# An audio tower on eight cores: Q and K in blocks of 128 rows, two heads' scores at once, another order in the MLP

## The chip, the cores and the metric

The kernel runs on the 8 cores of one Trainium2 chip. Each core takes one of the 8 samples and computes all of it; the cores share no data and never wait for each other. The metric is device microseconds of the slowest core. Every sample goes through the same instructions, so what differs between cores is when their first loads land and what clock TensorE is granted.

## What is computed

Per core a sample of 1024 tokens x 192 channels goes through three blocks (`L0_tok`, `L0_attn`, `L0_ffn` in the reference). The change touches the first and the third:

```python
# L0_tok: attention in 4 windows of 256 tokens, 12 heads of 16, queries pooled by 4
qkv = (x @ qkv_w.T + qkv_b).reshape(B, L, nw, 3, HEADS, HEAD_DIM)
...
q = q.reshape(B, HEADS, nw, Q_STRIDE, L // Q_STRIDE, HEAD_DIM).max(axis=3)
logits = jnp.einsum('bhwqd,bhwkd->bhwqk', q, k) * scale
attn = jax.nn.softmax(logits, axis=-1)
o = jnp.einsum('bhwqk,bhwkd->bhwqd', attn, v)
...
return o @ proj_w.T + proj_b
```

That leaves 256 tokens. The second block is a state-space layer (layer norm, input projection, convolution, scan written as matmuls over two chunks of 128 tokens, gate, output projection). The third is a nested mixture of experts: a router of 4 experts, ranks among the 256 tokens, a layer norm whose channels are cut by the expert chosen, one linear layer to 768 hidden rows (Gelu) and to Q, K and V of a second attention of 12 heads over the 256 tokens, and one linear layer back to 192 channels from both, gated.

Several products need more than one pass of TensorE's reduced fp32 format: a number is split into a high part (rounded) and a low part (the rest), and high x high, low x high and high x low are summed. 192 channels are kept as 128 rows and 64 rows; the 64 rows are doubled, with highs in rows 0 to 63 and lows in 64 to 127, so a projection costs 5 matmuls.

## The kernel before, in words

There is no loop over tiles that a compiler orders: five engines each have a queue written by hand, and semaphores tie them. The queues are the blocks `@block.sync` (SyncE, loads), `@block.tensor`, `@block.vector`, `@block.scalar` and `@block.gpsimd`. The order of lines in each is the order of the work, and an instruction that waits holds all behind it on its engine.

**Start.** SyncE loads x in two halves of 512 tokens, then columns of constants, V's weights, the triangles and the weights of later blocks (L320 to 339). ScalarE's queue loads Q's weights and then K's, 192 columns each, in rows of 768 bytes (L1214 to 1216). ScalarE rounds Q's weights and x (`wah`, `xah`, `xbhl`), VectorE makes their low parts (L841 to 850), GpSimd rounds K's weights and makes their low parts (L1417 to 1422), then V's, then splits the second block's weights (`win`) and the MLP's (`w1b`, `w1a`, L1456 and 1459).

**Projections** of Q and K go by halves of 96 rows (`HC`), 6 heads each: `project_q`, `project_k`, five matmuls of 512 columns per half and per 512 tokens, 8 halves in all. VectorE pools Q by 4 (`pool_q`, L865), adds the bias and scales (`scale_q`, L872); ScalarE masks the odd or even heads into `qmhl` (`high_q`, L1238) and VectorE makes the low part (`low_q`, L877). For K it is `high_k` (L1232) and `low_k` (L857).

**First attention.** A unit is 4 heads of one window, 12 units in all. `score_pair` (L426) issues two units: 12 matmuls, each over 32 rows of the array, the two units on different rows. `unit_max` (L892) gives the negated row maxima, `unit_exp` (L1257) the exponentials in two instructions, `turn` (L436) transposes them on TensorE, `unit_copy` (L901, L1268) moves them to SBUF by VectorE or ScalarE, `pv1` (L454) multiplies with V. `values` (L409 to 413) computes V for a window between units; `normalise1` divides by the row sums. The projection of the result starts at L518.

**Between.** The state-space block and the router are not touched, but for one wait: GpSimd adds the two halves of the MLP's second weights (`w2`, L1519) as soon as it is free. VectorE counts the chosen experts (`cnt`, L1163) and cuts the normalised channels (`yhat`, L1165) in that time.

**MLP and second attention.** `linear1` (L721) is five matmuls of 256 columns. The order is Q in two halves of 96 rows, K in two halves, 4 of the 6 blocks of hidden rows (`hidden3`, two blocks each), the scores of heads 0 and 1, the last two hidden blocks, V. ScalarE splits Q and K (L1386, L1390), then takes the three Gelus (L1395), loads the table of the exponential (L1397) and starts with the exponentials. The first two heads' scores are direct, 6 matmuls of 32 rows each on the same rows of the array (L760). For the other ten, 13 transfers of SyncE, ScalarE and GpSimd (L304, L308) stack the three pairs of parts to 96 rows, and a head's scores are 2 matmuls (L749). The loop over 12 heads issues the scores of head n + 2, some matmuls of the last linear layer (`output_mlp`, L783), and the transposes of head n; after heads 4 and 8 and at the end comes `pv3` (L772), four heads at once. VectorE normalises four heads in one go after heads 5 and 9 (L913 to 922).

PSUM has 8 banks. Names such as `SC1`, `TR1`, `VB`, `QB` say which bank serves what; a bank is written again only behind a wait for its last reader.

**Ballast.** TensorE's granted clock falls to half when it has been idle, so `keep_warm` (L390) issues matmuls without use in known gaps.

Of the kernel before, what the change touches and what calls it, by code (L numbers as in the profile page):

```python
# [49 lines left out]
HEADS = [2 * pair + e for j in range(GP) for pair in (j, j + GP) for e in range(2)]  # L50
# [18 lines left out]
def audio_tower(nc, xa_d, xb_d, wa_d, wb_d, cols_d, rows_d, wo_d, wina_d, winb_d, wout_d, wr_d, w1a_d, w1b_d,  # L69
                w2_d, tri_d, out):  # L70
    with ExitStack() as ctx:
# [14 lines left out]
        SC1, TR1, OB1 = (0, 1, 2, 5), (4, 3), (7, 6)  # L86
        VB = (7, 6, 7, 6)
        K1B, Q1B = (4, 3), (7, 6)
# [3 lines left out]
        QB, KB = (2, 4), (3, 0)  # L92
# [40 lines left out]
        def row(name):  # L133
# [3 lines left out]

        va = sb("va", [128, N // 128, H, 32])
# [41 lines left out]
            ("khl", [HC, 2, 2, N], F32R), ("qp", [HC, 2, 2, L // 2], F32), ("qmhl", [HC, 2, 2, 2, L], F32R),  # L180
# [4 lines left out]
         gx, gb, yah, yal, ybhl, ybc, q3m, k3m, qst3, kst3, rsum3) = phase([  # L185
# [9 lines left out]
            ("q3m", [HC, 2, 2, 2 * L], F32R), ("k3m", [HC, 2, 2, L], F32R), ("qst3", [SR, PAIRS, 2 * L], F32R),  # L195
            ("kst3", [SR, PAIRS, L], F32R),
# [24 lines left out]
        w_high, w_low, x_high, x_low = sem("w_high"), sem("w_low"), sem("x_high"), sem("x_low")  # L221
        wk_high, wk_low, warm = sem("wk_high"), sem("wk_low"), sem("warm")
        wv_high, wv_low = sem("wv_high"), sem("wv_low")
        bv_done = sem("bv_done")
        k_done, k_high, k_low = sem("k_done"), sem("k_high"), sem("k_low")
        q_done, q_pooled, q_scaled = sem("q_done"), sem("q_pooled"), sem("q_scaled")
# [32 lines left out]

        qk3_stacked = [sem(f"qk3_stacked{j}") for j in range(GP)]  # L260
        qk3_stacked_p = [sem(f"qk3_stacked_p{j}") for j in range(GP)]
# [14 lines left out]
        HALVES = [slice(k * ZX // 2, (k + 1) * ZX // 2) for k in range(2)]  # L276
        THIRDS = [slice(k * F1 // 3, (k + 1) * F1 // 3) for k in range(3)]
# [6 lines left out]
        DIRECT3 = 2  # L284
        Q_PARTS, K_PARTS = (0, 1, 0), (0, 0, 1)
# [4 lines left out]
        def score_bank(n):  # L290

            return SC1[n % 4] if n < U else SC[n % 3]
# [8 lines left out]

        def stack_q(eng, dst, src, r, j, signal, n=slice(None)):

            eng.dma_start(dst[32 * r:32 * r + 32, j:PAIRS:GP, n].bitcast(F32),  # L304
                          src[32 * j:32 * j + 32, Q_PARTS[r]].bitcast(F32)).then_inc(signal, 16)
# [13 lines left out]
        def _(sp):  # L319
# [43 lines left out]
            sp.wait_ge(stored, 16 * T2)  # L363


        QK3_STACKED, QK3_STACKED_P = (16 * 5, 16 * 4, 16 * 4), (16, 16 * 2, 16 * 2)

        @block.tensor
        def _(pe):
# [1251 lines left out]
```

## Time and profile before

| | |
|---|---|
| median of 3 runs, slowest core | 120.21 us (120.13 to 120.30) |
| the profiled execution, slowest core | 120.24 us |
| its span, core 4 | 118.4 us |
| spans of the eight cores | 114.8 to 118.4 us |
| TensorE matmul busy, core 4 | 102.6 us (87%) |
| TensorE weight loads busy | 74.2 us (63%) |
| VectorE busy | 75.9 us (64%) |
| ScalarE busy | 61.3 us (52%) |
| GpSimd busy | 53.2 us (45%) |
| moved by DMA | 8.88 MB, mean 75 GB/s |

The span runs from the first to the last instruction of a core; the execution's own time has 1.84 us more around it. The busy share of TensorE includes ballast, and matmuls overlap, so it is no measure of how much TensorE bounds. The chain of waits goes back from the last instruction, at each step to what released it. Engines are PE (TensorE), PEld (its weight loads), DVE (VectorE), ACT (ScalarE), POOL (GpSimd) and SP (SyncE); L436 is line 436 of the kernel.

### The profile page before, as it was taken

How to read it: one execution, taken by the hardware profiler on the slowest of the kernel's cores; microseconds unless marked ns; L12 is line 12 of the kernel's file. 1: busy time of each engine (PE TensorE's matmuls, PEld its weight loads, DVE VectorE, ACT ScalarE, POOL GpSimd, SP SyncE). 2: the span in 40 equal slices, each digit the busy share in tenths (PEclk: the TensorE clock that was granted, in tenths of full speed). 3: DMA queues.
4: the chain of work that ended last, by engine and by line, in shares of the span. 5: the costliest groups of instructions: out<-in, count | busy, mean ns of one | idle time of the engine just before them, and what ended most of it. 6: DMA issues, size and time to landing. Idle time of an engine off the chain costs nothing.

```text
span 118.4 us, 2476 instructions; the slowest of 8 cores (114.8 to 118.4 us)
## 1 busy us (share of the span) xinstructions
PE 102.6 (87%) x932; PEld 74.2 (63%) x935; DVE 75.9 (64%) x187; ACT 61.3 (52%) x137; POOL 53.2 (45%) x81
## 2 busy tenths in 40 slices
PE   5993799999899788979699898899699998979880
PEld 1341467687687667759675484553499986757460
DVE  0241976989981865866977946487553368595552
ACT  1533072973958490056978632600374499868400
POOL 8304969999991000250646002699009984000000
PEclk9999679999999999999999999999999999999999
DMA  2879999970500000000000000000007872000002
GB/s 87 158 166 309 253 218 320 427 229 7 116 6 3 3 6 0 0 0 6 0 0 3 0 6 0 0 0 0 0 6 166 221 165 48 0 0 6 0 0 66
DMA packets 4489, 8.88 MB, mean 75 GB/s; under 512 B 973, under 2 KB 2509, under 8 KB 4350
## 3 DMA queue, kind: packets, MB, share of 16 engines
q1 hardware_dynamic: 3486, 7.72, 24.4%
q10 hardware_dynamic: 800, 0.56, 2.2%
q0 software_dynamic: 192, 0.46, 1.6%
q8 instruction: 7, 0.11, 0.4%
q14 instruction: 4, 0.03, 0.1%
HBM read 6.42 MB, written 0.20 MB: 56 GB/s over the span
## 4 chain that ended last, share of the span: by engine, by line
PE 44%; DVE 25%; ACT 11%; DMA 7%; issue 6%; POOL 4%; ACTq 1%; DVEq 0%
DMA wb<-in_wb_dram 7%; PE ps L436 7%; PE ps L721 5%; ACT prob L1257 4%; DVE nmax L892 3%; DVE mix L1078 3%; DVE acc L1031 3%; PE ps L783 3%; PE ps L772 3%; PE ps L426 2%; PE ps L454 2%; PE ps L646 2%; PE ps L518 2%; DVE beats L1150 2%; PE ps L390 2%
## 5 line engine op out<-in xcount | busy, mean ns | idle before, releaser
L1257 ACT ACTIVATE prob<-ps,nmax 128x256 f32<-128x256 f32 x48 | 19.9, 485 | 6.2 <-DVE nmax L892 6.2
L892 DVE TENSOR_REDUCE nmax<-ps 128x2 f32<-128x512 f32 x24 | 15.7, 681 | 8.7 <-PE ps L749 3.5
L390 PE MATMUL ps<-onesb 128*128 128x512 bf16 (+1 forms) x62 | 16.4, 417 | 1.5 <-POOL onesb L1408 1.3
L436 PE MATMUL ps<-tri,prob 128*128 128x128 f32 x96 | 15.1, 282 | 1.5 <-ACT prob L1257 1.4
L436 PEld LDWEIGHTS ps<-tri,prob 128*128 128x128 f32 x96 | 10.5, 141 | 4.1 <-ACT prob L1257 2.8
L390 PEld LDWEIGHTS ps<-onesb 128*128 128x128 bf16 x65 | 6.5, 106 | 8.8 <-issue 3.0
L1475 POOL TENSOR_TENSOR rs<-vv,mhalf 128x2 f32<-128x2 f32 (+1 forms) x5 | 3.2, 647 | 7.4 <-DVE vv L970 7.3
L376 PE MATMUL ps<-xah,wah 128*96 128x512 f32 x8 | 3.8, 480 | 2.7 <-POOL wbl L1422 2.7
L454 PE MATMUL ps<-probT,va 128*32 128x64 f32 x192 | 5.2, 225 | 0.8 <-DVE probT L901 0.4
L426 PE MATMUL ps<-khl,qmhl 32*128 32x256 f32 x72 | 5.6, 292 | 0.0
L783 PE MATMUL ps<-w 128*128 128x192 f32 x24 | 5.3, 330 | 0.0
L1031 DVE SCALAR_TENSOR_TENSOR acc<-ps,cols,acc 128x253 f32<-128x253 f32 (+2 forms) x12 | 5.2, 476 | 0.1
L1491 POOL TENSOR_TENSOR a<-a,tri 128x768 f32<-128x768 f32 x2 | 2.9, 1468 | 5.2 <-DVE a L1052 5.2
L426 PEld LDWEIGHTS ps<-khl,qmhl 32*128 32x128 f32 x72 | 4.6, 184 | 1.1 <-issue 1.1
L1268 ACT ACTIVATE probT<-ps 128x512 f32<-128x512 f32 x8 | 4.9, 614 | 0.2 <-PE ps L436 0.2
L454 PEld LDWEIGHTS ps<-probT,va 128*32 128x32 f32 x192 | 3.2, 109 | 2.7 <-DVE probT L901 0.9
L749 PE MATMUL ps<-kst,qst 96*128 96x256 f32 x20 | 4.9, 326 | 0.0
L308 POOL DMA_DIRECT2D kst<-k3m x3 | 1.9, 626 | 5.9 <-ACT k3m L1390 5.9
L877 DVE SCALAR_TENSOR_TENSOR qmhl<-qp,cols,qmhl 96x256 fp32r<-96x256 f32 x4 | 3.5, 917 | 1.2 <-ACT qmhl L1238 1.2
L848 DVE TENSOR_TENSOR xal<-xa,xah 128x512 fp32r<-128x512 f32 x2 | 1.5, 732 | 4.3 <-ACT xah L1226 4.3
L1307 ACT ACTIVATE xnah<-ps,cols 128x256 fp32r<-128x256 f32 x1 | 0.6, 565 | 7.0 <-PE ps L532 7.0
L1519 POOL TENSOR_TENSOR w<-w 128x576 f32<-128x576 f32 x3 | 4.1, 1408 | 0.0
(266 smaller groups left out, 283.1 us busy)
## 6 DMA issues: line engine op xcount, KB each, us to landing
w<-in_w_dram SPq DMA_DIRECT2D x1, 1728.0 KB, 16.0
qst<-q3m SPq DMA_DIRECT2D x7, 128.0 KB, 3.3
w<-in_w1a_dram SPq DMA_DIRECT2D x1, 672.0 KB, 12.4
xa<-in_xa_dram SPq DMA_DIRECT2D x2, 256.0 KB, 5.2
rows<-in_rows_dram SPq DMA_DIRECT2D x1, 486.0 KB, 11.6
wina<-in_wina_dram SPq DMA_DIRECT2D x1, 451.0 KB, 7.9
winb<-in_winb_dram SPq DMA_DIRECT2D x2, 225.5 KB, 9.4
w<-in_w1b_dram SPq DMA_DIRECT2D x1, 341.2 KB
```

The source lines that it names most:

```text
L390: nc.tensor.matmul(ps[:, bank, 0:n], onesb[:, 0:128], onesb[:, 0:n], start=True, stop=True)
L426: last = nc.tensor.matmul(ps[:, score_bank(n), i * 256:(i + 1) * 256], qmhl[at, q, w // 2, i, mine], khl[at, k, i, w * KW:(w + 1) * KW], s ...
L436: last = nc.tensor.transpose(ps[:, turn_bank(n), kc * 256 + i * 128:kc * 256 + (i + 1) * 128], prob[:, n % 3, i * 256 + kc * 128:i * 256 + ...
L454: last = nc.tensor.matmul(ps[32 * j:32 * j + 32, OB1[w % 2], r * QW:(r + 1) * QW], va[:, 2 * w + kc, HEADS[4 * r + j], :], probT[:, n % 3, ...
L721: last = nc.tensor.matmul(o, w[:, at:at + m], y[:], start=(i == 0), stop=(i == len(PARTS1) - 1))
L749: last = nc.tensor.matmul(ps[:, SC[(U + n) % 3], i * 256:(i + 1) * 256], qst3[:, pair, e * L + i * 128:e * L + (i + 1) * 128], kst3[:, pai ...
L783: nc.tensor.matmul(ps[:, FB, t * C:(t + 1) * C], y2T[:, j, t * 128:(t + 1) * 128], w2[:, 0, j, :], start=False, stop=False)
L892: nc.vector.tensor_reduce(nmax[:, n % 4, :], ps[:, score_bank(n), :].rearrange("p (a n) -> p a n", a=2), AX.X, ALU.max, negate=True).then_ ...
L1031: nc.vector.scalar_tensor_tensor(acc[:, c, late:L], ps[:, XB[i], 0:L - late], col("cw", c * TAPS + k), acc[:, c, late:L], ALU.mult, ALU.ad ...
L1257: last = nc.scalar.activation(prob[:, n % 3, i * 256:(i + 1) * 256], ps[:, score_bank(n), i * 256:(i + 1) * 256], ACT.Exp, bias=nmax[:, n ...
L1268: nc.scalar.activation(probT[:, n % 3, :], ps[:, turn_bank(n), :], ACT.Copy).then_inc(pt_a, 1)
L1519: last = nc.gpsimd.tensor_tensor(w2[:, 0, j:j + 3], w2[:, 0, j:j + 3], w2[:, 1, j:j + 3], ALU.add)
```

## The change

Q and K of both attentions are projected in blocks of 128 rows: a block of Q's heads 0 to 7, one of K's heads 0 to 7, and one that holds the last 64 rows of both ("tail"). In the first attention that makes 6 projections of five matmuls in place of 8; in the MLP 3 in place of 4. The weights' columns are laid out in that order by the loads: six on ScalarE's queue, and eight in place of two for w1 on SyncE's.

```diff
-            for c, signal in ((slice(0, C), wq_in), (slice(C, 2 * C), wk_in)):
-                act.dma_start(wa[:, c], wa_d[:, c]).then_inc(signal, 16)
-                act.dma_start(wb[:, c], wb_d[:, c]).then_inc(signal, 16)
+            for c, src, signal in ((slice(0, 128), slice(0, 128), wq_in), (slice(128, 320), slice(C, 2 * C), wk_in),
+                                   (slice(320, 384), slice(128, C), wk_in)):
+                act.dma_start(wa[:, c], wa_d[:, src]).then_inc(signal, 16)
+                act.dma_start(wb[:, c], wb_d[:, src]).then_inc(signal, 16)
...
-            sp.dma_start(w1b, w1b_d).then_inc(w1b_in, 16)
-            sp.dma_start(w1a, w1a_d).then_inc(w1_in, 16)
+            for dst, src, signal in ((w1b, w1b_d, w1b_in), (w1a, w1a_d, w1_in)):
+                for at, of in W1_PIECES:
+                    sp.dma_start(dst[:, at], src[:, of]).then_inc(signal, 16)
```

GpSimd rounds 256 columns and then makes the low part of x's second half; VectorE makes the low parts of K's and the tail's weights. TensorE, first attention:

```diff
             pe.wait_ge(w_low, 2)
-            project_q((2, 3), 0, (0, 1))
+            project_first()
+            pe.wait_ge(wk_high, 2)
+            high_passes(KEYB[0], 0, KEY_COLS)
+            high_passes(TAILB[0], 0, TAIL_COLS)
             pe.wait_ge(wk_low, 2)
-            project_k(0, 0, 0)
-            project_k(1, 0, 1)
-            project_k(K1B[0], 1, 0)
-            pe.wait_ge(q_pooled, 2)
-            project_k(K1B[1], 1, 1)
+            low_passes(KEYB[0], 0, KEY_COLS)
+            low_passes(TAILB[0], 0, TAIL_COLS)
+            project(KEYB[1], 1, KEY_COLS)
+            project(TAILB[1], 1, TAIL_COLS)
             pe.wait_ge(q_low, 2)
             pe.wait_ge(k_low, 2)
             score_pair(0)
             score_pair(1)
-            project_q(Q1B, 1, (0,))
+            project(HEADB[1], 1, HEAD_COLS)
```

`high_passes` is three matmuls (high weights with high x, low x, and the doubled rows), `low_passes` two. `project_q(Q1B, 1, (1,))` behind the first `turn` goes. In `score_pair` the second half waits for the first:

```diff
                 for i in range(2):
+                    if i:
+                        pe.wait_ge(half_done, p + 1)
                     for q, k in ((0, 0), (1, 0), (0, 1)):
...
+                    if i == 0:
+                        last.then_inc(half_done, 1)
                 last.then_inc(s_done, 2)
```

`values(3)` goes to bank 0 and waits no more for a normalisation. VectorE's order (`bias_q` is one addition for both blocks, the scale moves into ScalarE's mask):

```diff
+            pool_q(0, 0)
...
+            pool_q(0, 1)
+            bias_q(0)
+            low_k(0, 0)
+            low_k(0, 1)
+            low_q(0, 0)
+            low_q(0, 1)
...
             low_k(1, 0)
             unit_max(0)
             unit_max(1)
+            low_k(1, 1)
+            pool_q(1, 1)
             unit_max(2)
-            low_k(1, 1)
+            unit_max(3)
             pool_q(1, 0)
-            unit_max(3)
-            pool_q(1, 1)
-            scale_q(1, 0)
-            scale_q(1, 1)
+            bias_q(1)
             low_q(1, 0)
             low_q(1, 1)
```

ScalarE's: `high_k(0, 0)`, `high_k(0, 1)`, `high_q(0)`, `high_k(1, 0)`, with `high_q(0)` third and no longer first. GpSimd, before the sums over w2:

```diff
             pool.wait_ge(w2_in, 16)
+            pool.wait_ge(yhat_ready, 1)
             for j in (0, 3, 6):
```

MLP and second attention, on TensorE:

```diff
+            linear1(ps[:, QB[0], 0:L], AT3[0], 128, True).then_inc(q3_done, 1)
+            linear1(ps[:, KB[0], 0:L], AT3[1], 128).then_inc(k3_done, 1)
...
+            for k in range(3):
+                hidden3(k)
...
+            pe.wait_ge(q3_low, 2)
+            pe.wait_ge(k3_low, 1)
+            scores3(0)
+            pe.wait_ge(gelu_done, 2)
...
             last.then_inc(v3_done, 1)
+            pe.wait_ge(gelu_done, 3)
+            linear1(ps[:, QB[1], 0:L], AT3[2], 128).then_inc(q3_done, 1)
...
             for n in range(U):
-                if n + 2 < U:
-                    if n >= 1:
-                        pe.wait_ge(exp_done, U + n)
-                    scores3(n + 2)
...
                 pe.wait_ge(exp_done, U + n + 1)
+                if n == 6:
+                    pe.wait_ge(q3_low, 4)
+                    pe.wait_ge(k3_low, 2)
+                if n % 2 == 0 and n + 2 < U:
+                    scores3(n + 2)
```

`scores3` now takes two heads that lie on different rows of the array, 12 direct matmuls of 32 rows in turn; all 13 stacking transfers go. ScalarE splits the tail of Q and K (three instructions, `high3(1)`) behind the exponentials of head 1, VectorE makes its low part (`low3(1)`, three instructions) behind the maximum of head 3. The normalisation of four heads is cut in three steps behind heads 5, 6, 7 and 9, 10, 11.

## Rows read from the trace of the kernel before

**Rows 1.** Spans and mean granted TensorE clock, by core

```profile
core 4: 118.4 us, clock 0.986
...
core 7: 117.0 us, clock 1.000
```

**Rows 2.** The chain that ended last, core 4: start us, us, piece

```profile
2.14 8.15 DMA wb<-in_wb_dram
...
85.89 4.45 PE ps L721 x36
90.35 1.61 PE ps L760 x12
...
96.84 0.24 PE ps L749 x2
```

**Rows 3.** Timeline, core 4, start: us, us long, engine, operation [idle before]

```profile
10.35 0.34 POOL L1417 CAST wah<-wa 128x192 fp32r<-128x192 f32 x1 [6.29 <-DMA wb<-in_wb_dram]
...
11.40 0.77 DVE L848 TENSOR_TENSOR xal<-xa,xah 128x512 fp32r<-128x512 f32 x1 [2.83 <-ACT xah L1226]
11.59 1.03 POOL L1422 TENSOR_TENSOR wbl<-wb,wbh 128x192 fp32r<-128x192 f32 x1
...
12.67 0.64 PE L376 MATMUL ps<-xah,wah 128*96 128x512 f32 x1 [2.65 <-POOL wbl L1422]
...
13.19 1.29 DVE L865 TENSOR_REDUCE qp<-ps 96x128 f32<-96x512 f32 x2
...
15.91 0.88 DVE L877 SCALAR_TENSOR_TENSOR qmhl<-qp,cols,qmhl 96x256 fp32r<-96x256 f32 x2 [0.64 <-ACT qmhl L1238]
...
16.88 1.41 DVE L857 SCALAR_TENSOR_TENSOR khl<-ps,cols,khl 96x512 fp32r<-96x512 f32 x2
...
19.02 1.69 PE L426 MATMUL ps<-khl,qmhl 32*128 32x256 f32 x24
...
20.04 1.89 DVE L892 TENSOR_REDUCE nmax<-ps 128x2 f32<-128x512 f32 x3 [0.60 <-PE ps L426]
```

**Rows 4.** Windows, core 4: length, busy us by engine, granted clock, DMA, GB/s

```profile
13.00:14.00 1.00, 1.00 (x4) 0.59 (x3) 0.97 (x3) 0.00 (x0) 1.00 (x3) 0.50 1.04 241
16.00:17.00 1.00, 1.00 (x5) 0.70 (x4) 0.91 (x3) 1.00 (x3) 0.44 (x1) 0.89 1.10 205
96.18:111.28 15.10, 13.23 (x113) 10.23 (x112) 11.35 (x22) 12.55 (x30) 2.89 (x6) 1.00 0.13 27
```

**Rows 5.** Timeline, core 4, first attention

```profile
22.07 1.55 ACT L1257 ACTIVATE prob<-ps,nmax 128x256 f32<-128x256 f32 x4
...
25.40 0.97 PE L426 MATMUL ps<-khl,qmhl 32*128 32x256 f32 x12
...
26.02 3.70 POOL L1459 TENSOR_TENSOR w1bl<-w,w1bh 65x448 fp32r<-65x448 f32 x3
26.09 2.63 DVE L877 SCALAR_TENSOR_TENSOR qmhl<-qp,cols,qmhl 96x256 fp32r<-96x256 f32 x2 [0.57 <-ACT qmhl L1238]
...
26.31 0.36 PE L409 MATMUL ps<-wah,xah 128*128 128x192 f32 x1
...
28.65 1.27 DVE L892 TENSOR_REDUCE nmax<-ps 128x2 f32<-128x512 f32 x2
...
39.55 0.35 PE L409 MATMUL ps<-wah,xah 128*128 128x192 f32 x1 [0.73 <-DVE otA L913]
...
46.54 2.22 PE L518 MATMUL ps<-wo,oT 128*128 128x192 f32 x12 [0.40 <-DVE oT L922]
```

**Rows 6.** Timeline, core 4, experts' choice

```profile
78.69 4.12 POOL L1519 TENSOR_TENSOR w<-w 128x576 f32<-128x576 f32 x3
...
81.81 1.03 DVE L1163 TENSOR_TENSOR cnt<-sel 128x2 f32<-128x2 f32 x1
...
83.03 0.15 DVE L1163 TENSOR_TENSOR cnt<-sel,cnt 128x2 f32<-128x2 f32 x1
```

**Rows 7.** Timeline, core 4, end of the loop of heads

```profile
111.28 1.07 PE L772 MATMUL ps<-dec,va 128*32 128x256 f32 x16 [0.36 <-ACT dec L1276]
```

More of the change, by code:

```diff
@@ L49 @@
 SCALE = float(D) ** -0.5
-HEADS = [2 * pair + e for j in range(GP) for pair in (j, j + GP) for e in range(2)]
+HEADS = [2 * pair + e for pair in (0, 1, 2, 3, 5, 4) for e in range(2)]
 EPS5, EPS6 = 1e-5, 1e-6
@@ new lines, in high_passes, with low_passes @@
+                pe.wait_ge(x_low1 if tb else x_low, 1)
+                nc.tensor.matmul(o, wh, xal[:, n], start=False, stop=False)
+                pe.wait_ge(x_low1 if tb else x_low, 2)
+                nc.tensor.matmul(o, wb_, xbhl[:, n], start=False, stop=False)
+            def low_passes(bank, tb, c):
+                n, o = slice(tb * 512, (tb + 1) * 512), ps[:, bank, :]
+                wl, wb_ = wal[:, c], wbl[:, c]
+                nc.tensor.matmul(o, wl, xah[:, n], start=False, stop=False)
+                nc.tensor.matmul(o, wb_, xbhl[:, n], start=False, stop=True).then_inc(proj_done, 1)
@@ new lines, in project_first @@
+            def project_first():
+                o, c = ps[:, HEADB[0], :], HEAD_COLS
+                pe.wait_ge(x_high, 1)
+                nc.tensor.matmul(o, wah[:, c], xah[:, 0:512], start=True, stop=False)
+                nc.tensor.matmul(o, wal[:, c], xah[:, 0:512], start=False, stop=False)
+                pe.wait_ge(x_low, 1)
+                nc.tensor.matmul(o, wah[:, c], xal[:, 0:512], start=False, stop=False)
+                pe.wait_ge(x_low, 2)
+                nc.tensor.matmul(o, wbl[:, c], xbhl[:, 0:512], start=False, stop=False)
+                nc.tensor.matmul(o, wbh[:, c], xbhl[:, 0:512], start=False, stop=True).then_inc(proj_done, 1)
@@ L393, in _ @@
             keep_warm(7, WARM_START)
-            def project_k(bank, tb, half):
-                qk_by_high(bank, C + half * HC, tb)
-                qk_by_low(bank, C + half * HC, tb).then_inc(k_done, 1)
-            def project_q(banks, tb, halves):
-                for half in halves:
-                    qk_by_high(banks[half], half * HC, tb)
-                for half in halves:
-                    qk_by_low(banks[half], half * HC, tb).then_inc(q_done, 1)
             def values(k, i):
@@ L884, in _ @@
-            for step in (pool_q, scale_q, low_q, low_k):
-                step(0, 0)
-                step(0, 1)
+            low_x()
+            c = slice(128, 2 * C)
+            dve.wait_ge(wk_high, 1)
+            nc.vector.tensor_tensor(wal[:, c], wa[:, c], wah[:, c].bitcast(F32), ALU.subtract).then_inc(wk_low, 1)
+            dve.wait_ge(wk_high, 2)
+            nc.vector.tensor_tensor(wbl[:, c], wb[:, c], wbh[:, c].bitcast(F32), ALU.subtract).then_inc(wk_low, 1)
+            pool_q(0, 0)
@@ L1520, in _ @@
             last.then_inc(setup_p, 1)
-            pool.wait_ge(k3_high, 2)
-            for j in range(GP):
-                stack_k(pool, kst3, k3m, 1, j, qk3_stacked_p[j])
-                if j:
-                    pool.wait_ge(q3_low, 4)
-                    stack_q(pool, qst3, q3m, 1, j, qk3_stacked_p[j])
             pool.wait_ge(root3_done, 1)
```

301 lines of the change are left out of this document (150 added, 151 removed).

## The prediction

> **What bounds the kernel now.** I read the spans by core first, as the metric is the slowest core: core 4, 118.4 us [rows 1]. The profiled execution took 120.24 us, 1.84 us more than that span, and the median of the runs shown is 120.21: the sum is made against 120.24, and 0.03 us lies between them. TensorE is busy 87% of the span, but much of that is ballast, so I read the chain of waits next and then, in the three stretches that the change touches, the timeline of core 4 and its busy time by window. Three things are to be seen.
>
> In the start the chain runs through the last weight transfer of Q and K, 8.15 us long [rows 2], then GpSimd's four instructions on K's weights, then TensorE. TensorE has idled 2.65 us when it resumes at 12.67 us [rows 3], and the granted clock reads 0.50 (its 1.2 GHz level) at 13 us and 0.89 in the window from 16 us, so full clock is back near 16.2 us [rows 4]. The first scores start at 19.02 us [rows 3].
>
> In the middle of the first attention VectorE and ScalarE hand each other the second half of Q. Two `low_q` take 2.63 us there, against 0.88 us earlier; GpSimd is inside its three subtractions of w1b then [rows 3, 5].
>
> At the experts' choice a 128x2 addition on VectorE takes 1.03 us and ends as GpSimd's sums over w2 end (78.69 + 4.12 = 82.81); the next such addition takes 0.15 us [rows 6]. In the MLP the chain is TensorE's up to the first scores, 4.45 us for 36 matmuls [rows 2]; the loop of 12 heads then runs 15.1 us from first turn to last value product, TensorE busy 13.2 and ScalarE 12.6 of them [rows 4].
>
> **The change, part by part.**
>
> *Arrival of the weights.* ScalarE's queue carries the same 384 KB in six transfers instead of four, the last two with 256-byte rows. No row shows such a load. Below: the bytes are the same and fewer come ahead of K's, so 0, or 0.2 us earlier. Above: 128 rows of 768 bytes took 8.15 us from issue to landing beside x [rows 2]; at that price a row, two more transfers would be many us late, but x's second half has landed before its low part starts at 11.40 us [rows 3], so they meet a queue that is past its 2 KB rows. I bound it at 1.5 us and take 0.8, nearer to the byte count. The Trainium skill (DMA: Bandwidth & Descriptors, Specifications) wants at least 512 bytes a descriptor for full rate; by that rule 64 KB in such rows cost like 128 KB, and the arrival would be nearer my upper end. No row here tests it.
>
> *First projections.* GpSimd's casts have 256 columns instead of 192: 0.34 us [rows 3] becomes 0.45, twice. TensorE may resume behind them, at 10.35 + 0.8 + 0.9 = 12.05 us, as the low weights are wanted six matmuls later. Those are VectorE's work now, and x's second low half is GpSimd's; all of it reads two SBUF operands. Where such a pair met before, wbl, begun inside xal, ended 0.45 us after xal [rows 3]; here one waits for the other's 1.3 us, which only a slow TensorE hides. TensorE's first pass is 5 matmuls instead of 10, ends near 9.25 us, and leaves 2.8 us of idling against 2.65: I take the clock as lost again. Eight matmuls at 0.43 and two at 0.23 us (512 columns at the two levels) end Q's tail at 16.2 us. From there the chain is VectorE's: pool 0.65, bias 0.42 (priced as one `low_q`), two `low_k` 1.41, two `low_q` 0.88 [rows 3]; with hand-overs, first scores at 19.6 us against 19.02: **+0.5**. TensorE's 20 matmuls end near 18.4, beside it.
>
> *Scores in halves.* Each pair of units now waits between its halves for its own matmuls. 24 take 1.69 us and 12 take 0.97 [rows 3, 5], so one costs 0.06 and the last one's way out 0.3: the wait costs 0.28 us a pair. First maximum: 19.6 + 0.97 + 0.28 + 0.05 = 20.9, against 20.04 [rows 3]: **+0.8** so far.
>
> *Middle.* Five matmuls of 0.23 us go (1.15 us of TensorE), and one scaling of VectorE (0.4). But the maximum of unit 2 moves behind a `low_k` and a pooling, so unit 2's exponentials start at about 25.0 us, not at 22.07 + 0.78 [rows 5]. Queued behind them on ScalarE are a copy, unit 3's exponentials and `high_q`, which starts near 27.0. GpSimd's w1b subtractions, at 26.02 before [rows 5], move back 1 us (later weights, x's halves), so `low_q` meets them again and pays again. Fifth maximum: about 29.9, against 28.65 [rows 5]: **+1.3**. Up to the output projection, 46.54 us before, two or three halves' waits are on the chain (+0.7), and the 0.73 us of idling before `values(3)` goes, as it gets a bank that is free [rows 5]. Net 0. Stage: **+1.3 us**.
>
> *w2's sums behind yhat.* 1.03 becomes 0.17: **-0.86 us** [rows 6]. The sums then run beside VectorE instructions that read PSUM, and end near 88 us, before TensorE wants w2 at 93. The w1 pieces and SyncE's six more issues are hidden: w1 is wanted by TensorE only in the MLP.
>
> *MLP and second attention.* Five matmuls of 0.12 us go (-0.58), and the first two heads' scores cost 0.91 us (12 on two row tiles: 25.40 to 26.31 [rows 5]) instead of 1.61 [rows 2]: -0.70. The Gelus and the table load end 3 us sooner, but TensorE is not free sooner than 95.5: the third pair's scores come ahead of the first turn (+0.67). Loop start: **-0.7**. In the loop ten scores of 0.24 us [rows 2] become five pairs of 0.91: +2.15 us of TensorE. It idles 1.87 of 15.10 us now [rows 4]. If that fills completely the loop takes 15.4 us, if not at all 17.25. A pair starts only when both its banks' exponentials are through, and the next exponentials wait for pair and maximum, so I take 16.2, in the middle: **+1.1**. The last value product starts 0.4 us after the old 111.28 [rows 7]. Ends: -0.4 and +1.4. The Trainium skill (TensorEngine Tiling, Key Properties) says that a change of tiling mode drains TensorE, which speaks against this part: by it every pair pays once more on its way in, some 0.2 us by the step from 0.74 to 0.91. The stacking transfers were hidden, and are gone; the second Q and K rows cost ScalarE 1.1 and VectorE 1.3 us inside the loop, covered while they wait for pair 2; without that cover, +1.1.
>
> **Sum**: 1.3 - 0.86 + 0.4 = +0.85; 120.24 + 0.85 = 121.1 us.
>
> **Rivals.**
>
> *Faster: clock held.* At full clock Q's tail ends at about 13.8 us and the first scores start between 17.1 and 18.8 (the collision of xal and the low weights). Best case -1.4 for the stage, -1.9 in all: 118.3 us. For it: core 7 shows a granted clock of 1.000 over the whole span [rows 1]. Against: the slowest core idles longer than before.
>
> *Faster: middle covered.* If unit 2's later maximum and the halves' waits fall into slack, the removed matmuls count: stage 0 to -0.2, in all 119.6 us. For it: 1.15 us of TensorE really goes. Against: the old chain there is VectorE's and ScalarE's.
>
> *Slower still: short rows.* K's weights 1.5 us late and pairs at 1.0 us: +0.7 and +0.6 more, 122.4 us. It decides once the cast of K's weights starts after 11.5 us on the slowest core.
>
> *Nothing*: gains and losses cancel, 120.2 us.
>
> **Chances.** Forecast 0.41, short rows 0.11, nothing 0.07, middle covered 0.23, clock held 0.18. A measurement of this kernel tells about 0.2% from no change. So faster 0.41, same 0.07, slower 0.52. Both signs hold much of it: the forecast's own range is 120.6 to 121.9; the range over the cases is 118.5 to 122.6 us.
>
> **What would show it.** Right, step by step: K's weights cast from 10.8 to 11.5 us on the slowest core; granted clock 0.50 for 3 us behind it; first scores near 19.6; 0.3 us between a pair's halves; ScalarE idle before unit 2's exponentials; `low_q` over 2 us again; the 128x2 addition at 0.17; the loop at 16 us. Wrong, if the first scores start before 18.5 us, or the output projection no later than 46.5, on the slowest core.

## The result, and the profile after

The changed kernel took 121.88 us in the median of 7 runs (120.8 to 123.23), beside 120.3 us (120.13 to 120.55, 7 runs) of the kernel before on the same chip: ratio 1.0102, 95% interval 1.0054 to 1.015. Measured again in the experiments, on another occasion, it was 1.016 (1.0086 to 1.0234), with medians of 122.15 and 119.58 us. It is slower, as forecast; the forecast was +0.85 us, the medians differ by 1.58, and 121.88 lies 0.02 us inside the forecast's own range. A ratio leaves out disturbed runs (among them every run more than 1.5% above the fastest of its kernel) and a median is taken over all, so the two can differ.

The profiled run took 121.05 us. First its cores, with span and mean granted clock of each.

```profile
core 2: 119.2 us, clock 0.971
...
core 5: 116.3 us, clock 0.998
core 6: 116.7 us, clock 0.997
```

Core 2 is the slowest. Its start by the timeline (start, duration, instruction, and in brackets the idle time before it with what ended it):

```profile
10.72 0.40 POOL L1453 CAST wah<-wa 128x256 fp32r<-128x256 f32 x1 [6.39 <-DMA wb<-in_wb_dram]
...
11.15 0.59 DVE L878 TENSOR_TENSOR wal<-wa,wah 128x256 fp32r<-128x256 f32 x1 [3.30 <-POOL wah L1453]
...
11.51 1.39 POOL L1458 TENSOR_TENSOR xal<-xa,xah 128x512 fp32r<-128x512 f32 x1
11.52 0.50 PE L370 MATMUL ps<-xah,wah 128*128 128x512 f32 x1 [2.85 <-POOL wbh L1454]
11.67 1.51 DVE L880 TENSOR_TENSOR wbl<-wb,wbh 128x256 fp32r<-128x256 f32 x1
...
13.23 0.50 PE L379 MATMUL ps<-xah,wal 128*128 128x512 f32 x1
...
17.23 1.16 DVE L871 SCALAR_TENSOR_TENSOR qmhl<-qp,cols,qmhl 128x256 fp32r<-128x256 f32 x2
...
18.45 2.52 PE L429 MATMUL ps<-khl,qmhl 32*128 32x256 f32 x22 [1.75 <-DVE qmhl L871]
...
19.80 1.29 DVE L895 TENSOR_REDUCE nmax<-ps 128x2 f32<-128x512 f32 x2 [0.74 <-PE ps L429]
```

Against [rows 3]: K's cast starts at 10.72 us, TensorE resumes behind the casts (L370) and not behind the low weights, and the first scores start at 18.45 us where core 4 of before had 19.02. VectorE's `wbl` takes 1.51 us, where its neighbour `wal` of the same size took 0.59, and ends 0.28 us after GpSimd's `xal`. That is the collision that the prediction named. It agrees with the Trainium skill (SBUF — State Buffer, Who interferes with whom), by which a VectorE instruction with two inputs in SBUF contends with a GpSimd instruction that reads SBUF; here it cost 0.9 us of VectorE. What it costs the path shows below, where the weights come sooner and it does not happen on some cores.

The new thing is 1.75 us of idle TensorE just ahead of the first scores; the cores of before that idled there had 0.39 to 1.12. The same core by windows (length; busy time and count of PE, PEld, DVE, ACT and POOL; granted clock; DMA share; GB/s):

```profile
12.00:14.00 2.00, 1.95 (x9) 1.29 (x8) 1.78 (x2) 0.11 (x1) 1.85 (x2) 1.00 1.05 221
14.00:16.00 2.00, 2.00 (x10) 1.64 (x9) 1.36 (x3) 1.35 (x3) 1.94 (x5) 1.00 1.04 232
16.00:18.00 2.00, 0.70 (x4) 0.24 (x2) 2.00 (x4) 1.39 (x3) 1.84 (x4) 1.00 1.04 198
18.00:20.00 2.00, 1.49 (x18) 1.19 (x18) 1.26 (x3) 0.00 (x0) 1.81 (x4) 1.00 1.08 230
20.00:22.00 2.00, 1.93 (x9) 1.51 (x9) 1.13 (x3) 1.48 (x4) 1.83 (x3) 0.55 1.10 379
22.00:24.00 2.00, 2.00 (x9) 1.51 (x9) 1.94 (x3) 0.65 (x2) 1.84 (x3) 0.60 1.08 428
```

The clock is 1.00 at 12 to 16 us, where [rows 4] had 0.50 at 13 us, and falls to its 1.2 GHz level from 20 to 24 us, behind a window in which TensorE was busy 0.70 of 2.00 us. Six of the eight cores show such a fall between 16 and 26 us, two of them for 6.8 us instead of 3.4; in the profile of before it is one. Core 2 falls a second time, at 54 us:

```profile
54.00:56.00 2.00, 2.00 (x11) 1.96 (x11) 0.82 (x5) 0.76 (x3) 0.00 (x0) 0.58 0.03 8
```

Such a second fall, begun between 50 and 60 us, is on four of the eight cores here and on three of before.

At the experts' choice GpSimd's sums now wait for yhat, and the first addition on VectorE takes 0.16 us, as against 1.03 us in [rows 6]:

```profile
82.85 0.16 DVE L1173 TENSOR_TENSOR cnt<-sel 128x2 f32<-128x2 f32 x1
...
83.98 1.40 POOL L1563 TENSOR_TENSOR w<-w 128x576 f32<-128x576 f32 x1 [4.21 <-DVE yhat L1175]
...
84.64 0.38 ACT L1407 ACTIVATE yah<-ps 128x256 fp32r<-128x256 f32 x1 [0.81 <-PE ps L716]
```

And the second attention's loop, from the first turn to the last value product, in one window; [rows 4] has 15.10 us with TensorE busy 13.23 of them:

```profile
95.56:112.19 16.63, 14.72 (x145) 11.06 (x143) 12.59 (x25) 12.30 (x28) 0.15 (x1) 1.00 0.01 1
```

TensorE's busy time grew by 1.49 us and its idle time did not shrink (1.87 to 1.91).

Most stages have one length, within some 0.1 us, on all cores that keep their clock. One has two lengths in the 96-column kernels: from the first maximum to the output projection, 32 of the 41 cores with the clock kept there took 25.97 to 26.00 us, and nine, on which the second half's two `low_q` took 2.63 us or more, 26.42 to 26.58 (core 4 of before is one: 26.50). The table has the commoner length. Times in us:

| Stage | before | after | change |
|---|---|---|---|
| K's cast starts (mean, 48 cores of six profiles with the old loads, 48 of six with the new) | 8.71 | 9.65 | +0.94 |
| cast to first scores (mean of 8 cores, first profiles) | 8.41 | 7.67 | -0.74 |
| first scores to first maximum | 1.01 | 1.34 | +0.33 |
| first maximum to output projection, clock kept | 25.98 (some 26.5) | 26.53 | +0.55 |
| selection (L1154/L1164) to first copy of the turned yhat | 2.93 | 2.06 | -0.87 |
| that copy to the loop's first turn | 11.74 | 10.92 | -0.82 |
| loop | 15.10 | 16.63 | +1.53 |

The sum is +0.9 us for a core that keeps its clock. What a fall costs can be read within the first profile of the changed kernel: from the first maximum to the output projection the two cores that keep the clock take 26.53 us, the four with 3.4 us at the half clock 27.1 to 27.2, the two with 6.8 us 28.5 to 28.6.

In the timed runs of the experiments, cores with a mean granted clock above 0.993 spanned 115.86 us before (69 cores of 20 runs) and 116.50 after (7 cores of 6 later runs), +0.6. Over all cores of those runs the means are 116.4 and 118.2 us with clocks of 0.987 and 0.971: by this estimate about 1.2 us more of the mean core is the clock's. The slowest core of a run, which is the metric, went from 118.0 to 120.3 us in the mean, +2.3. The theory to test is then: *a small loss at kept clock, from the arrival, the score pairs and the loop, and a greater one because the idle time ahead of the first scores brings the half clock.* Its main rival: the loop's direct pairs carry the loss by themselves.

### The profile page after: what moved, and what is told of

Its sections match the earlier page's. It is cut to its first block, busy times and chain, and to the rows that moved or that the text cites. A ratio compares the mean times of both kernels' runs of the same rounds, so it can differ in the third digit from the quotient of the medians.

```text
span 119.2 us, 2519 instructions; the slowest of 8 cores (116.3 to 119.2 us)
## 1 busy us (share of the span) xinstructions
PE 103.4 (87%) x957; PEld 75.5 (63%) x960; DVE 74.3 (62%) x185; ACT 62.9 (53%) x142; POOL 51.8 (43%) x78
## 4 chain that ended last, share of the span: by engine, by line
PE 57%; DVE 18%; ACT 8%; DMA 6%; issue 3%; POOL 2%; ACTq 2%; DVEq 0%
PE ps L440 7%; DMA wb<-in_wb_dram 6%; PE ps L429 6%; PE ps L729 4%; PE ps L755 4%; PE ps L591 3%; PE ps L460 3%; PE ps L779 3%; PE ps L401 3%; PE ps L768 3%; ACT prob L1288 2%; DVE nmax L895 2%; PE ps L654 2%; PE ps L526 2%; DVE beats L1160 2%
## 5 line engine op out<-in xcount | busy, mean ns | idle before, releaser
L429 PE MATMUL ps<-khl,qmhl 32*128 32x256 f32 x72 | 7.6, 323 | 2.1 <-DVE qmhl L871 1.7
L429 PEld LDWEIGHTS ps<-khl,qmhl 32*128 32x128 f32 x72 | 5.2, 194 | 4.4 <-DVE qmhl L871 2.2
L755 PE MATMUL ps<-k3m,q3m 32*128 32x256 f32 x72 | 5.8, 293 | 1.4 <-ACT prob L1288 1.4
L755 PEld LDWEIGHTS ps<-k3m,q3m 32*128 32x128 f32 x72 | 4.6, 183 | 2.8 <-ACT prob L1288 2.2
L370 PE MATMUL ps<-xah,wah 128*128 128x512 f32 x5 | 2.5, 496 | 2.9 <-POOL wbh L1454 2.9
L779 PEld LDWEIGHTS ps<-w 128*128 128x128 f32 x24 | 3.8, 190 | 0.8 <-issue 0.8
L1546 POOL TENSOR_TENSOR rt<-ms,mhalf 128x2 f32<-128x2 f32 x1 | 0.7, 717 | 7.6 <-DVE ms L1114 7.6
```

The costliest lines, as they stand in the source:

```text
L429: last = nc.tensor.matmul(scores_of(n)[:, i, :], qmhl[at:at + 32, q, w // 2, j, mine], khl[at:at + 32, k, j, w * KW:(w + 1) * KW], start=( ...
L755: last = nc.tensor.matmul(ps[:, SC[(U + u) % 3], i * 256:(i + 1) * 256], q3m[at:at + 32, part_q, half, e * L + i * 128:e * L + (i + 1) * 128],
L779: nc.tensor.matmul(ps[:, FB, t * C:(t + 1) * C], y2T[:, j, t * 128:(t + 1) * 128], w2[:, 0, j, :], start=False, stop=False)
```

## The experiments

### The two halves of the change

`early_alone` is the kernel before with everything of the change up to the output projection; `late_alone` is the kernel before with the rest, and with the mask rows that it reads. The weight orders of the two attentions are kept apart for this, with one list more:

```diff
 HEADS = [2 * pair + e for pair in (0, 1, 2, 3, 5, 4) for e in range(2)]
+HEADS3 = [2 * pair + e for j in range(GP) for pair in (j, j + GP) for e in range(2)]
```

> The kernel before with the first attention's part of the change alone (Q and K in blocks of 128 rows, the half's wait, the weights in three pieces); MLP and second attention as before. Theory (clock): a core that keeps its clock gains about 1.0 us up to the first scores and gives back 0.3 to the first maximum and 0.55 to the output projection, so it comes out level; but cores fall to the half clock behind the first scores and again some 30 us later, at 1.1 to 1.3 us for each stretch, so the slowest core is +1.0 to +1.6 us, ratio 1.009 to 1.013, with most cores' granted clock at 0.955 to 0.975. Rival (second attention's loop carries the loss): the loop is not in this kernel, so -0.3 to +0.3 us, ratio 0.998 to 1.003.

> The kernel before with the MLP's and second attention's part of the change alone, the wait ahead of w2's sums in it. Theory (clock): the sums' wait -0.87 us, the MLP's new order -0.8, the loop +1.5: -0.2 us, ratio 0.997 to 1.000, and the granted clocks stay at the spread of the kernel before. Rival (the loop's pairs of direct scores carry the loss of the whole change): +0.8 us or more, ratio 1.006 or more.

Early alone: 1.0125 (1.0075 to 1.0175). All eight cores fall to the half clock between 16 and 28 us, three of them for 6.8 us. Late alone: 1.0002 (0.9965 to 1.0038), no fall there on any core, clocks of 0.971 to 1.000, and the loop at 16.64 us. Ratios and falls are as the theory has them, and the rival is out: the loop's loss is real, but -0.87 and -0.82 us pay for it. The whole loss is made before the output projection. One part of the expectation failed: cores that keep their clock do not come out level in the early half. The three of them in the timed runs spanned 116.90 us against 115.86, +1.0, near the +1.1 of the first four rows of the table. So before the output projection the longer stages cost a core about 1.0 us with no fall at all, and the falls come on top.

### The wait ahead of w2's sums, alone

```diff
             pool.wait_ge(w2_in, 16)
+            pool.wait_ge(yhat_ready, 1)
             for j in (0, 3, 6):
```

> The kernel before with one line: GpSimd waits for yhat_ready ahead of w2's sums. Theory: the last selection to the first copy of the turned yhat goes from 2.93 to 2.06 us on every core, and nothing behind it takes it back, -0.87 us, ratio 0.993. Rival (the sums are then late for the output, or GpSimd's later steps are): the gain is given back in part, ratio 0.996 to 1.000.

118.92 us in the median of 9 runs, ratio 0.9907 (0.987 to 0.9944): the lowest median of the kernels here that leave nothing out, and faster than before and after. The rows of core 2, which answer to [rows 6]:

```profile
81.24 0.16 DVE L1163 TENSOR_TENSOR cnt<-sel 128x2 f32<-128x2 f32 x1
...
82.37 2.78 POOL L1520 TENSOR_TENSOR w<-w 128x576 f32<-128x576 f32 x2 [4.22 <-DVE yhat L1165]
...
83.03 0.38 ACT L1377 ACTIVATE yah<-ps 128x256 fp32r<-128x256 f32 x1 [0.81 <-PE ps L708]
```

The stage is 2.06 us where it was 2.93, and nothing later takes the gain back (114.95 us at full clock, against 115.86): GpSimd had the time.

### Filling the idle time ahead of the first scores

```diff
             project(TAILB[1], 1, TAIL_COLS)
+            keep_warm(6, 8)
             pe.wait_ge(q_low, 2)
```

> The changed kernel with 8 more ballast matmuls of 512 columns on a free bank between the last projection and the first scores (8 x 0.21 us, in the 1.75 us in which TensorE waits for VectorE's low parts). Theory (the idle stretch ahead of the first scores costs the clock): no core shows the half clock between 16 and 26 us, the slowest core gains 1.0 to 1.6 us on the changed kernel, ratio to before 0.997 to 1.002. Rival (the clock falls whatever TensorE does there, or the loss is not the clock's): the fall stays, ratio to before 1.009 to 1.013, or more if the ballast delays the scores.

No core fell between 16 and 25 us, and the first scores were not delayed: so far the theory. But three of the eight began a fall between 25 and 28 us, and the time got worse: a median of 124.23 us beside 119.94, ratio 1.0201 (1.0141 to 1.0261). Core 2 of the profiled run:

```profile
24.00:26.00 2.00, 1.21 (x25) 1.05 (x23) 1.19 (x3) 2.00 (x6) 1.86 (x3) 1.00 0.56 209
26.00:28.00 2.00, 2.00 (x33) 1.42 (x23) 2.00 (x4) 0.82 (x4) 1.84 (x3) 0.55 0.02 3
...
36.00:38.00 2.00, 2.00 (x11) 2.00 (x10) 1.29 (x2) 0.00 (x0) 0.00 (x0) 0.50 0.00 0
38.00:40.00 2.00, 2.00 (x27) 1.37 (x29) 0.00 (x0) 1.22 (x3) 0.00 (x0) 0.54 0.00 0
```

This core, which had no idle time ahead of its scores, sits at the half clock for 13.6 us from 26 us on, and spans 121.9 us, while five of the others span 116.3 to 117.5. In 4 of the 6 timed runs one core had a clock of 0.931 to 0.944; in the 20 of the kernel before none had one under 0.970. Half the ballast:

> The changed kernel with 4 ballast matmuls between the last projection and the first scores, so that some 0.9 of TensorE's 1.75 us of idle time ahead of them stays. With 8 of them no core fell to the half clock between 16 and 25 us, but in most runs one core then stayed at it for up to 13.6 us from 25 us on. Theory (the length of the idle time sets the early fall, as in the kernel before where a core with 0.94 us kept its clock and one with 1.42 us lost it; the late long fall comes from the denser work ahead of it): at most 2 of 8 cores fall between 16 and 25 us, the long fall is rare, and the ratio to before is 0.997 to 1.006. Rival (either ballast costs what it gives): ratio 1.010 to 1.020.

In the profile two cores of 8 fell, those with 0.82 and 0.86 us of idle time left, among others of the same idle time that did not. The long fall was gone. But the ratio is 1.0156 (1.0091 to 1.0222): no gain on the changed kernel, and the expectation was wrong. The mean of all cores fell by 0.4 us (118.2 to 117.8), the mean of the slowest by no more than 0.4 (120.0 and 120.3 in the two series of the changed kernel, 119.9 here).

The timed runs show that the profile flatters this ballast. Cores with a mean clock of 0.975 or less are 44 of 56 in the changed kernel's first runs, 34 of 64 here and 43 of 160 in the 20 runs of before, and the mean clock rose from 0.971 to 0.979, about half of the way to before's 0.987. Half of the clock's 1.2 us is 0.6, and cores at full clock spanned 0.15 us more than without the ballast (116.65 and 116.50): an estimate of 0.45 us, beside the 0.4 seen. So the clock's price holds on the mean core. That filling the idle time wins anything on the slowest core is not shown. On the kernel before, with the wait:

```diff
             project_k(K1B[1], 1, 1)
+            keep_warm(5, 4)
```

> The kernel before with the wait ahead of w2's sums and 4 ballast matmuls on a free bank between the last projection of the first group and the first scores. Theory: fewer of its cores fall at 18 to 22 us (1 or 2 of 8 did), which is worth 0.2 to 0.6 us on the slowest core, ratio to before 0.985 to 0.991. Rival: the ballast brings the long fall of the run with 8, ratio 0.995 or more. The wait alone gave 0.991.

0.9924 (0.9885 to 0.9964), beside 0.9907 without the ballast: no core of 8 fell at 16 to 28 us, the mean clock rose from 0.989 to 0.993, and nothing was gained. The mean core stayed at 115.4 us.

### The kernel before, made to idle

The mirror image: the 96-column blocks stay and the idle time grows, by one VectorE operation more.

```diff
                 step(0, 0)
+                if step is low_k:
+                    dve.wait_ge(k_high, 2)
+                    nc.vector.scalar_tensor_tensor(held[:], ps[0:HC, 1, :], col("bk", 1)[0:HC],
+                                                   khl[:, 0, 1, 0:512].bitcast(F32), ALU.add, ALU.subtract)
                 step(0, 1)
```

> The kernel before with one operation more on VectorE (the last low part of K once more, into a spare tile) ahead of what the first scores wait for: TensorE's idle time ahead of them grows from 0.95 to 1.4 us by some 0.7 us, to that of the changed kernel or more; its matmuls, with 96 columns of weights, stay. Theory (the idle time ahead of the first scores brings the fall): 5 or more of 8 cores at the half clock between 16 and 26 us where the kernel before shows 1 or 2, 0.7 us for the hold and 0.7 to 1.3 us for the clock, ratio 1.011 to 1.018. Rival (blocks of 128 rows bring it, by drawing more): still 0 to 2 of 8 cores, ratio 1.004 to 1.008.

1.0163 (1.0089 to 1.0237), in the theory's range and outside the rival's; the idle time rose to between 1.04 and 2.16 us. The parts are not those of the theory, though: cores at full clock spanned 116.95 us (11 cores) against 115.88, so the operation itself costs 1.1 us where 0.7 was expected, and the mean core, 118.1 against 116.5, leaves some 0.5 us for the clock. Core 3, the scores and the windows behind them:

```profile
17.92 1.40 PE L427 MATMUL ps<-khl,qmhl 32*128 32x256 f32 x19 [2.16 <-DVE khl L858]
```

```profile
16.00:18.00 2.00, 0.08 (x2) 0.11 (x3) 2.00 (x4) 0.82 (x2) 1.47 (x3) 1.00 0.99 207
18.00:20.00 2.00, 2.00 (x24) 1.85 (x24) 1.50 (x3) 0.34 (x1) 1.85 (x3) 0.69 1.03 240
20.00:22.00 2.00, 2.00 (x6) 1.32 (x6) 1.63 (x3) 2.00 (x6) 1.84 (x3) 0.50 1.10 414
22.00:24.00 2.00, 2.00 (x8) 1.53 (x7) 1.28 (x2) 1.09 (x4) 1.86 (x3) 0.50 1.07 426
24.00:26.00 2.00, 2.00 (x10) 1.57 (x8) 0.45 (x1) 0.74 (x3) 1.79 (x4) 0.61 0.83 270
```

Four of 8 cores fell, two for 6.8 us; "5 or more" was expected. All four had idled 1.59 us or more, and of the other four one had (2.07 us) and kept its clock. Cores on which a fall began between 16 and 28 us, by TensorE's idle time ahead of the first scores, over all profiles of the study but `two_waits`, whose pairs wait inside (four of its eight cores fell, with the ballast ahead of them):

| Idle time of | 96-column blocks | 128-column blocks |
|---|---|---|
| 1.39 us or more | 6 of 7 | 25 of 27 |
| 0.6 to 1.35 us | 1 of 26 | 5 of 13 |
| less | 0 of 15 | 3 of 16 |

The three are those of `ballast_8`, which began behind 25 us. Idle time is what tells most falls apart, in both kinds. In the middle row the wider blocks fall more often; whether their width or what else differs in that kernel does it, no run here separates.

### The arrival of the weights

The changed loads bring K's and Q's last columns in two transfers for each array, one in rows of 256 bytes. Here they are laid out ahead of the launch so that one does:

```diff
-            for c, src, signal in ((slice(0, 128), slice(0, 128), wq_in), (slice(128, 320), slice(C, 2 * C), wk_in),
-                                   (slice(320, 384), slice(128, C), wk_in)):
-                act.dma_start(wa[:, c], wa_d[:, src]).then_inc(signal, 16)
+            for c, signal in ((slice(0, 128), wq_in), (slice(128, 384), wk_in)):
+                act.dma_start(wa[:, c], wa_d[:, c]).then_inc(signal, 16)
...
+    laid = np.r_[0:128, C:2 * C, 128:C, 2 * C:3 * C]
```

> The changed kernel with the weights of the first attention laid out ahead of the launch in the order in which it wants them, so that the last 256 columns of Q and K come by one transfer for each array (rows of 1,024 bytes) where the changed kernel has two (192 columns, and 64 columns in rows of 256 bytes). GpSimd's cast of K's weights starts at 9.66 us in the mean over the 32 cores of four profiles with the changed loads, at 8.71 us over the 48 cores of six with the old ones. Theory (the short rows and the two transfers more make the weights late): the mean cast at 8.7 to 9.1 us, ratio to before 1.002 to 1.007, the falls to the half clock as in the changed kernel. Rival (the 256 columns that the cast now waits for, where it waited for 192, make them late): 9.4 to 9.9 us, ratio 1.009 to 1.014.

> The changed kernel again, beside the one with the weights laid out. Both theories: ratio 1.009 to 1.015, between 5 and 8 of its cores at the half clock between 16 and 26 us, K's cast at 9.4 to 9.8 us in the mean.

K's cast started at 8.54 us in the mean, beside 9.96 us in the changed kernel's profile of the same series, and the ratio was 0.9974 (0.9913 to 1.0036) beside 1.016: more than expected. The transfers (KB, us from issue to landing) of core 2, changed kernel and then laid out:

```profile
wa<-in_wa_dram ACTq DMA_DIRECT2D x1, 96.0 KB, 4.1
wb<-in_wb_dram ACTq DMA_DIRECT2D x1, 96.0 KB, 6.1
...
wa<-in_wa_dram ACTq DMA_DIRECT2D x1, 32.0 KB, 6.4
wb<-in_wb_dram ACTq DMA_DIRECT2D x1, 32.0 KB, 7.6
```

```profile
wa<-in_wa_dram ACTq DMA_DIRECT2D x1, 128.0 KB, 5.0
wb<-in_wb_dram ACTq DMA_DIRECT2D x1, 128.0 KB, 6.1
```

The same 128 KB land as early as the first 96 KB of them did. The Trainium skill (DMA: Bandwidth & Descriptors, Specifications) gives 512 bytes as the smallest transfer for line rate; that 32 KB in rows of 256 bytes took 1.5 us longer from issue to landing than 96 KB in rows of 768 agrees with it, but rows and the number of transfers changed together here.

Cores at full clock spanned 115.39 us (23 cores), against 116.50: -1.1. That is not the arrival alone. On five cores of the profile the idle time ahead of the scores was down to 0.80 to 0.85 us, and the first scores came 6.95 to 7.21 us behind the cast instead of 7.7. These are the five on which VectorE began `wbl` ahead of GpSimd's `xal`, and it took 0.41 us. Core 2:

```profile
9.27 0.41 DVE L880 TENSOR_TENSOR wbl<-wb,wbh 128x256 fp32r<-128x256 f32 x1
9.61 1.30 POOL L1457 TENSOR_TENSOR xal<-xa,xah 128x512 fp32r<-128x512 f32 x1 [0.54 <-ACT xah L1247]
15.30 2.35 PE L429 MATMUL ps<-khl,qmhl 32*128 32x256 f32 x24 [0.80 <-DVE qmhl L871]
```

On the other three it fell inside `xal`, took 1.50 to 1.55 us as on every core of the changed kernel, and the idle time was 1.44 to 1.74 us. So the collision is on the path once the clock is kept: with it come about 0.9 of the 1.75 us of idle TensorE and up to 0.7 us ahead of the first scores. No run changes it alone.

There is a price on the other side. Over all 12 runs the medians are 120.75 and 119.58 us, a ratio of 1.010, and in 4 of the runs one core had a clock of 0.930 to 0.944, as with the ballast of 8. The gain on the changed kernel is plain either way; whether this form is level with before is not.

### The loop, in one pass

```diff
-                    for part_q, part_k in ((0, 0), (1, 0), (0, 1)):
+                    for part_q, part_k in ((0, 0),):
```

> The kernel before with the late part of the change alone, and in the second attention's loop one matmul for each half of a unit's scores, not three: the two products with the low parts are left out (in the scores ahead of the loop too). From the first turn of the loop to the last value product the full form takes 16.63 us and the kernel before 15.10 on every core. Theory (the pairs' TensorE time, 0.98 us of 12 matmuls between an exponential and the next maxima where two stacked matmuls took 0.48, carries the loop's loss): 15.0 to 15.6 us. Rival (the pairing itself does, both units' scores now waiting for the exponential that frees their bank): 16.1 to 16.6 us.

15.21 us on every core. With four matmuls a pair instead of 12 the loop is within 0.11 us of the old 15.10, so 1.42 of the 1.53 us are the matmuls of the two further products, and 0.1 is left for the pairing and all else that changed in the loop.

```profile
93.42:108.63 15.21, 13.06 (x113) 9.11 (x111) 12.52 (x25) 12.70 (x30) 0.89 (x1) 1.00 0.01 1
```

### The middle of the first attention

Both kernels carry the ballast of 8, to be read on cores that keep their clock. First the third unit's maximum:

```diff
             unit_max(1)
+            unit_max(2)
             low_k(1, 1)
             pool_q(1, 1)
-            unit_max(2)
```

> The changed kernel with 8 ballast matmuls ahead of the first scores (so that the clock is kept there) and, on VectorE, the third unit's maximum again ahead of the low part of K's last rows and of Q's second pooling. From the first maximum to the output projection the kernel before takes 25.98 us on every core that keeps its clock, the changed kernel 26.53 us, with the ballast too. Theory (the order on VectorE costs the 0.55 us): 25.9 to 26.2 us. Rival (the waits between the halves of the score pairs cost it): 26.4 to 26.6 us.

25.68 us on seven of 8 cores, 0.85 less than 26.53 and 0.3 less than the commoner length of the kernel before: the theory's direction, and more than it. Core 4 here, and then core 5 of the changed kernel, whose clock held too; both have their first maximum near 18 us:

```profile
17.96 1.88 DVE L896 TENSOR_REDUCE nmax<-ps 128x2 f32<-128x512 f32 x3 [0.73 <-PE ps L429]
...
23.97 1.43 DVE L872 SCALAR_TENSOR_TENSOR qmhl<-qp,cols,qmhl 128x256 fp32r<-128x256 f32 x2 [0.58 <-ACT qmhl L1269]
```

```profile
18.15 1.29 DVE L895 TENSOR_REDUCE nmax<-ps 128x2 f32<-128x512 f32 x2 [0.73 <-PE ps L429]
...
21.81 1.29 DVE L895 TENSOR_REDUCE nmax<-ps 128x2 f32<-128x512 f32 x2
...
22.54 0.84 ACT L1288 ACTIVATE prob<-ps,nmax 128x256 f32<-128x256 f32 x2 [1.54 <-DVE nmax L895]
...
25.02 1.78 DVE L871 SCALAR_TENSOR_TENSOR qmhl<-qp,cols,qmhl 128x256 fp32r<-128x256 f32 x2 [0.81 <-ACT qmhl L1268]
```

Three maxima go together, and `low_q` comes 0.86 us sooner against the first maximum (6.01 us behind it, not 6.87). In the changed kernel ScalarE idles 1.54 us for the third maximum. Then the waits inside a pair, three where the changed kernel has one:

```diff
                     for q, k in ((0, 0), (1, 0), (0, 1)):
+                        if q:
+                            pe.wait_ge(pass_done, 2 * p + i + 1)
                         for n in units:
```

> The changed kernel with the 8 ballast matmuls and, in each half of each score pair of the first attention, one more wait of TensorE on its own results, behind the first of the three products. One wait took a pair from 0.97 to 1.30 us. Theory (the waits are on the path at the first scores and covered later): a pair at 1.9 to 2.0 us, first scores to first maximum 1.34 -> 2.0 us, first maximum to output projection 26.5 to 27.2 us. Rival (they are on the path all through, six pairs with 0.66 us more each): 28.5 to 30 us.

```profile
23.99 1.96 PE L431 MATMUL ps<-khl,qmhl 32*128 32x256 f32 x12
```

A pair takes 1.96 us (1.30 with one wait, 0.97 with none), the first maximum comes 2.00 us behind the first scores, and the output projection 28.82 us behind it on cores that keep the clock: +2.3, in the rival's range. Four pairs lie between them, and the second pair runs on behind the first maximum: 8 to 10 more waits of 0.33 us make 2.6 to 3.3, so most of them are on the path. The change's own waits there are half as many and cost, by that, an estimated 1.15 us. With the order's 0.85 that is 2.0, of which 0.55 are seen; about 1.45 us come from elsewhere, as 1.15 us of matmuls that are gone could.

## Why the forecast came out as it did, step by step

The direction came from steps that the runs show; that the size came so near is in part luck. These held: the *w2 sums*, -0.87 for -0.86; the *halves' wait*, +0.33 for +0.28 a pair; the *loop start*, -0.8 for -0.7; the *arrival*, +0.94 in the mean over many profiles for +0.8, though on the slowest core K's cast started at 10.72 us, +0.37 and just short of its 10.8 to 11.5; and, as a mean at kept clock, the *stage up to the output projection*, +0.94 - 0.74 + 0.33 + 0.55 = +1.1 for +1.3.

On the two cores that the sum was made for, core 4 of before and core 2 here, the parts are others. The output projection starts only 0.34 us later (46.54 and 46.88), not 1.3: K's cast +0.37, from there to the first scores -0.94, to the first maximum +0.33, the middle +0.58, nearly all of it the half clock (27.08 us, beside 26.50 on core 4 and 26.53 on the changed kernel's cores that keep their clock). Then the second fall, at 54 us, costs core 2 another 0.70 us up to the copy of the turned `yhat` (37.76 us, beside 37.06 on cores without it). It stood in no term. With the sums' wait, -0.87, and +0.74 for the MLP and the loop the last value product starts 0.91 us later, for a forecast of +0.84: two errors that cancel.

These did not hold.

*"I take the clock as lost again"* at 12 us is the step that failed. The slowest core idled 2.85 us there and kept it, as did all eight cores of the first profile. Of its own two checks for being wrong, one came true: the first scores at 18.45 us, before 18.5 (the projection was at 46.88, just behind 46.5). The rival "clock held" had this right, but ended its account there. The clock fell a few us later, behind an idle time that the step had not looked at: it had priced VectorE's chain of pooling, bias and low parts and never asked what TensorE does beside it. The cost of that fall (about 1.2 us on the mean core) stood in no term; the 1.15 us that the first scores came before their 19.6 pay for it, by chance. The prediction had seen the collision that goes with about half of that idle time, and under the right condition: only a slow TensorE would hide it.

*The loop*, +1.53 for +1.1, was mis-sized. The prediction added 2.15 us of TensorE and let half of its 1.87 us of idle time fill. The busy time grew by 1.49 only, and nothing filled: the idle time is still 1.91. The 2.15 us count a pair twice. Of the ten scores and five pairs one each lies ahead of the first turn, and had been paid for in the loop's start (+0.67); the nine and four behind it come, at the prediction's own prices, to 3.64 - 2.16 = +1.48. The Trainium skill (TensorEngine Tiling (Array Packing), Key Properties) says that a change of tiling mode drains TensorE. The extra price that the prediction put on it, some 0.2 us a pair, was not needed: a pair took 0.98 us of matmuls, and the one-pass loop, which changes tiling as often, was within 0.11 us of the stacked one.

*The middle* was right as a net and wrong in its parts. It charged the halves' waits 0.7 us and took them as paid for by a bank that is free; they cost an estimated 1.15 us. It saw unit 2's maximum as late, and this was worth 0.85. The two `low_q`, forecast at over 2 us again, took 1.78.

Of the rivals, *short rows* is the one nearest in cause: removing them gave back 1.1 us at full clock, part of it by ending the collision on most cores.

## What to carry to other kernels

When a change shortens TensorE's part of a chain, look at what TensorE does while the other engines finish: matmuls removed there turn into idle time, and the clock can be lost right behind it, on work that was not touched. Ask of each piece of a change what it gives alone. One line (a GpSimd pass held back until VectorE is through) gave 0.9% in the old kernel, and the other parts hid it. Where two engines' instructions collide, look at which begins first: the same subtraction took 0.41 us when it began ahead and 1.5 us when it began behind. When a tile is cut differently from the array it is loaded from, lay the array out accordingly before cutting its transfer in pieces.

The versions that beat the changed kernel are the old one with that wait (0.9907; 0.9924 with the ballast too) and the changed one with its weights laid out (0.9974, and 1.010 by the medians). The latter with the third maximum first and less to wait for in the pairs was not run. Taking the wait between the halves away was not tried, since the halves write one bank from different rows of the array.

## What the hardware showed that was not expected

- The half clock has two faces here. One follows an idle time: 3.4 or 6.8 us long, on 6 to 8 cores of the changed kernel. The other came where that idle time was filled or shortened: 13.6 us on one core of the one profile that caught it (core 2, 26 to 40 us), with a mean clock of 0.944. A core at 0.930 to 0.944 is in 4 of 6 runs with the ballast of 8, in 4 of 12 with the weights laid out, and in none of the 20 runs of before. What sets it off stays open.
- A later fall, begun between 50 and 60 us, is in nearly all kernels, on 3 of 8 cores of before and 4, 5 and 7 in the profiles of the changed kernel, of its repetition and of the early half alone. What ties it to the first stays open.
- Filling the idle time made the first kind rarer (cores with a clock of 0.975 or less: 44 of 56 in the changed kernel, 34 of 64 with the ballast of 4, 9 of 48 with that of 8) and did not lower the time (1.0156 and 1.0201, beside 1.0102 and 1.016). With the ballast of 8 the long fall is the price; why that of 4 gave the slowest core so little stays open.
- 128 KB in rows of 1,024 bytes landed after 6.1 us; 96 KB in rows of 768 bytes and then 32 KB in rows of 256 landed after 6.1 and 7.6 us (core 2 of either profile).
